# Queue orders, raw-sum gates and bias placement in a two-block post-norm decoder on eight cores

## The chip, the cores and the metric

One Trainium2 chip, all 8 of its cores; each core takes 4 of the 32 sequences and no core talks to another. The metric is the device time in microseconds (us) of the slowest core.

## The reference

Two decoder blocks on x of shape (32, 64, 128), each with a self attention, a cross attention on ctx and a feed-forward part, with a layer norm after each residual sum:

```
x = norm(x + linear_attention(x))             # A: phi(q) (phi(k)^T v), phi = elu + 1
x = norm(x + cross_attention_0(x, ctx))       # B: 16 heads of 8, causal mask
x = norm(x + ffn_0(x))                        # C: 2 shared + 4 routed Relu experts, top 2 of a softmax gate
x = norm(x + self_attention_1(x))             # D: rotary positions, causal mask
x = norm(x + cross_attention_1(ctx, x))       # E: relative bias, key mask
x = norm(x + ffn_1(x))                        # F: last of 8 experts alone, exact Gelu:
#   p = softmax(x @ Wr.T)[:, 7];  y = (gelu(x @ W1[7] + b1[7]) @ W2[7] + b2[7]) * p
```

## The kernel before

A core's 256 tokens are two tiles (t = 0, 1) of 128 tokens, two sequences in each. Everything is unrolled; the order on each engine is the order in which its block in the code issues instructions, written out by hand, and engines meet at semaphores only. So an instruction that waits holds all that its engine's queue has behind it.

A layer's tokens stand in `x_new[n, t]` (tokens in partitions) and, turned by TensorE (`turn_x`) and copied by ScalarE (`take_xT`), in `xT[n, t]` (features in partitions). A layer norm is `collect` and `variance` on VectorE, the deviation on GpSimd (a power of -0.5, `BY_POWER`) or on ScalarE (a logarithm and an exponential, `BY_LOG`), and `normalize` on VectorE.

Attention (`attention_body`, for B, D and E): TensorE projects queries (`project`), multiplies them with masked keys (`scores`); VectorE takes the row maximum over a tile's 16 heads (`maximum`) and subtracts it (`shift`); ScalarE exponentiates; TensorE turns the probabilities (`turn_probs`, `turn_last_probs`), multiplies them with the values (`attend`); VectorE divides (`divide_heads`); TensorE turns the heads, ScalarE copies them (`take_headsT`), and TensorE projects (`project_out`) onto a residual that a matmul with the identity has put into PSUM (`open_out`). B's and D's residual has the output bias added by GpSimd (`add_output_bias`). Layer D's keys and queries are rotated: `open_rotated` puts biases into PSUM, `project_rotated` multiplies, VectorE forms two products and their sum (`rope_products`, `rope_sum`), and the keys are masked head by head by ScalarE (`mask_keys`, KEYS_ACT of 8) and the rest by GpSimd (`mask_turned_keys`).

Layer C runs 24 blocks of 128 hidden columns (`hidden_half` for one tile, `hidden` for both), each activated by ScalarE (`activate`) and multiplied back (`output`), three blocks behind. fp32 matmuls are two passes through TensorE. For experts 3 and 4 (`SPLIT`) VectorE splits weights and x into high and low fp32r halves (`split_weight`, `split_input`), and three single passes take the place of two. GpSimd's `add_key_mask` (two instructions into `rel_keys`) waits for the x halves.

Layer F has 4 blocks. Its router's weight needs eight powers of e for each token, which GpSimd raises (`exponentiate_gate`, base_e to the power of `g_shifted`). Tile 1's logits already come from the sum before the norm, turned (`turned_sum`, `gate_raw`, with a gate whose columns are centred), tile 0's from xT[4] (`gate`). VectorE's `router_maximum`, `router_shift` and `router_weight` are the other steps of the softmax; the last weighting is

```
dve.scalar_tensor_tensor(y_F[:, t, :], acc_bank[NE][t][:, t * D:(t + 1) * D],
                         g_probs[:, t, NR - 1:NR], x_new[:, 4, t, :], ALU.mult, ALU.add)
```

with the output bias in the accumulator already, by TensorE's `open_last` (ones times b2). `keep_busy` matmuls have no use but to occupy TensorE.

Of the kernel before, what the change touches and what calls it, by code (L numbers as in the profile page):

```python
# [9 lines left out]
ALU = mybir.AluOpType  # L10
# [21 lines left out]
TOP_K = 2  # L32
BUCKETS = 32
# [13 lines left out]
KEYS_ACT, MASK_SPLIT = 4, 3  # L47
# [58 lines left out]
def build(nc, x, xT_in, ctxT_in, pack_a, pack_b, pack_c, rows, w_experts, b2_rows, rel_table, key_mask, out):  # L106
    with ExitStack() as ctx:
# [71 lines left out]
        w_hi, w_lo = (sb(n, [P, 2, F], F32R) for n in ("w_hi", "w_lo"))  # L179
        x_hi, x_lo = (sb(n, [P, N], F32R) for n in ("x_hi", "x_lo"))  # L180
        minus_mean, gate_centred, turned_y = sb("minus_mean", [P, P]), sb("gate_centred", [P, NR]), sb("turned_y", [P, P])
# [75 lines left out]
        logits_F = [ps_m[0][:, 0:NR], ps_s[1][1][:, P:P + NR]]  # L257
# [16 lines left out]
        SPLIT = (NS + 1, NS + 2)  # L274
# [47 lines left out]
        def _(pe):  # L322
# [164 lines left out]
            def attend(lay, t, half):  # L487
# [6 lines left out]
                for i in range(half * PAIRS, (half + 1) * PAIRS):  # L494
                    if (t, half, i) == (1, 1, PAIRS + 2):
                        pe.wait_ge(s_probsT[1], lay.tile(1))
                    for b in range(BT):
                        mm = pe.matmul(ps_m[t][batch(b), i * 2 * HV:(i + 1) * 2 * HV], probsT[:, t, i, batch(b)],  # L498
                                       v_heads[lay.name][:, t * BT + b, i, :], start=True, stop=True)
# [7 lines left out]
            def project_out(lay, t):  # L507
                pe.wait_ge(s_headsT, lay.tile(t))
                pe.matmul(y_sum[t], headsT[:, t, :], W(f"{lay.name}_wo"), start=False, stop=True).then_inc(s_y, 1)  # L509

            def open_out(lay, t):
# [4 lines left out]
                pe.matmul(y_sum[t], source[:, tok(t)], ident, start=True, stop=False)  # L516

            def attention_body(lay, following=None):


                n = lay.norm + 1
                turn_probs(lay, 0, 0)
                turn_probs(lay, 0, 1)
                attend(lay, 0, 0)
# [4 lines left out]
                open_out(lay, 0)  # L529
                project_out(lay, 0)  # L530
                attend(lay, 1, 0)
# [5 lines left out]
                elif lay is LAYER_B:  # L537
                    turn_x(1, 0)
                else:
                    open_last(0)  # L540
                turn_heads(lay, 1)
                open_out(lay, 1)
                if lay is LAYER_B:
                    first_tile_C()
                    return
                if lay is LAYER_E:
                    open_turned_sum()
                turn_x(n, 0)
                project_out(lay, 1)
                if following:  # L550
# [5 lines left out]
                    keep_busy(ps_t[0], 1)  # L556
# [4 lines left out]
                else:  # L561
                    turned_sum()
                    gate(1, 0)
                    first_tile_F()

            def gate(f, t):
                pe.wait_ge(s_xT, normed(1 + 3 * f, t))
                n, name = (NE, "C_gate") if f == 0 else (NR, "F_gate")
                to = ps_gate[:, t * NE:(t + 1) * NE] if f == 0 else logits_F[t]
                if f == 0:  # L570
                    pe.wait_ge(s_pc, 16)
# [974 lines left out]
```

## Time and profile before

| | |
|---|---|
| time, median of 3 runs | 87.63 us (87.05 to 87.64) |
| the profiled execution | 87.95 us, span of its slowest core 86.2 us (cores 84.4 to 86.2) |
| TensorE, VectorE, ScalarE, GpSimd busy | 75.6, 59.2, 51.6, 22.9 us |
| weight loads busy (beside matmuls) | 58.4 us |
| granted TensorE clock, mean of the core | 0.996 of full speed |

The span is from the first to the last instruction of the slowest core; the time has 1.75 us more around it. Busy times add up over stages that are bound by different things. In rows PE is TensorE, DVE VectorE, ACT ScalarE, POOL GpSimd, and L with a number is a line of the kernel; a row with x8 merges eight instructions, with the time that they covered together. A tile's name in a row is the program's (numbers left out): ps_s, ps_m and ps_t are PSUM banks, and `shifted` also holds the hidden blocks of C and F.

### The profile page before, as it was taken

The numbers are of one execution on the slowest core, as the hardware profiler recorded it, in microseconds if no ns is written. First come the engines' busy times: TensorE is split into PE (matmuls) and PEld (weight loads), VectorE is DVE, ScalarE is ACT, GpSimd is POOL, SyncE is SP. The second block draws the span as 40 slices with busy tenths as digits, with TensorE's granted clock in tenths as the row PEclk, the third lists the DMA queues.
The fourth block names the chain that finished last, engine by engine and source line by source line (L and its number), as shares of the span: only waits on it lengthen the run. The fifth ranks groups of instructions, "written<-read, shape, count | busy, mean of one in ns | idle before, by whom it ended". The sixth has DMA issues, their size and how long they took to land.

```text
span 86.2 us, 1927 instructions; the slowest of 8 cores (84.4 to 86.2 us)
## 1 busy us (share of the span) xinstructions
PE 75.6 (88%) x702; PEld 58.4 (68%) x702; DVE 59.2 (69%) x168; ACT 51.6 (60%) x137; POOL 22.9 (27%) x32
## 2 busy tenths in 40 slices
PE   5899995969969999999999898889999899989910
PEld 2397653328749999999999796338773348879900
DVE  2213888698842899989506396998874998755770
ACT  4133666759438648756564524699856298837670
POOL 7310106400002029900000043699000000208820
PEclk9999999999999999999999999999999999999998
DMA  0889999999998100000000000000000000000002
GB/s 16 161 205 224 243 271 321 303 316 318 259 141 222 42 4 0 0 0 0 8 0 0 0 0 0 0 0 8 0 0 0 0 0 8 0 0 0 0 4 65
DMA packets 3197, 6.75 MB, mean 78 GB/s; under 512 B 370, under 2 KB 1779, under 8 KB 3188
## 3 DMA queue, kind: packets, MB, share of 16 engines
q1 hardware_dynamic: 2900, 6.44, 28.8%
q10 hardware_dynamic: 288, 0.20, 0.7%
q8 instruction: 5, 0.08, 0.4%
q14 instruction: 4, 0.03, 0.1%
HBM read 6.50 MB, written 0.13 MB: 77 GB/s over the span
## 4 chain that ended last, share of the span: by engine, by line
PE 55%; DVE 21%; ACT 11%; issue 4%; POOL 3%; DMA 3%; ACTq 0%
PE ps_s L643 7%; PE ps_m L498 5%; PE ps_s L609 5%; PE ps_m L643 4%; PE ps_s L457 4%; DMA row<-in_rows 3%; DVE row_max L1118 3%; ACT k_heads_D L849 3%; DVE stats L1058 2%; PE ps_t L471 2%; ACT probs L858 2%; PE ps_m L509 2%; PE ps_s L627 2%; PE ps_t L643 2%; POOL g_exp L1371 2%
## 5 line engine op out<-in xcount | busy, mean ns | idle before, releaser
L898 ACT ACTIVATE shifted<-ps_s,pc 128x128 f32<-128x128 f32 (+1 forms) x44 | 16.5, 395 | 8.9 <-PE ps_s L609 4.9
L1355 POOL TENSOR_TENSOR rstd<-var_eps,minus_half 128x1 f32<-128x1 f32 x6 | 3.4, 565 | 46.6 <-DVE var_eps L1066 46.6
L609 PE MATMUL ps_s<-xT,w_ff 128*128 128x128 f32 x64 | 11.3, 279 | 0.0
L609 PEld LDWEIGHTS ps_s<-xT,w_ff 128*128 128x128 f32 x64 | 9.1, 192 | 0.2 <-ACT shifted L898 0.2
L643 PE MATMUL ps_s<-w_ff,shifted 128*128 128x128 f32 x48 | 8.7, 282 | 0.0
L1118 DVE TENSOR_REDUCE row_max<-ps_s 128x16 f32<-128x1024 f32 x6 | 7.3, 1224 | 1.1 <-PE ps_s L457 0.9
L1132 DVE TENSOR_TENSOR shifted<-ps_s,row_max 128x512 f32<-128x512 f32 x12 | 7.7, 686 | 0.2
L643 PEld LDWEIGHTS ps_s<-w_ff,shifted 128*128 128x128 f32 x48 | 7.1, 191 | 0.2
L471 PEld LDWEIGHTS ps_t<-pa,probs 128*128 128x128 f32 x36 | 3.8, 140 | 4.5 <-ACT probs L858 4.3
L471 PE MATMUL ps_t<-pa,probs 128*128 128x128 f32 x36 | 5.7, 286 | 1.3 <-ACT probs L858 1.1
L858 ACT ACTIVATE probs<-shifted 128x512 f32<-128x512 f32 x9 | 5.5, 629 | 2.0 <-DVE shifted L1132 1.9
L1406 POOL TENSOR_TENSOR rel_keys<-rel,key_neg 128x1024 f32<-128x1024 f32 x2 | 4.7, 2382 | 3.6 <-issue 3.6
L643 PE MATMUL ps_t<-w_ff,shifted 128*128 128x128 f32 x32 | 5.2, 289 | 0.3 <-ACT shifted L898 0.3
L457 PE MATMUL ps_s<-k_heads_B,qT 64*64 64x512 f32 x32 | 4.7, 612 | 0.3
L849 ACT ACTIVATE k_heads_D<-qkT,pa 128x128 f32<-128x128 f32 x8 | 2.7, 393 | 3.7 <-DVE qkT L1113 3.7
L643 PE MATMUL ps_m<-w_ff,shifted 128*128 128x128 f32 x32 | 4.9, 274 | 0.0
L643 PEld LDWEIGHTS ps_t<-w_ff,shifted 128*128 128x128 f32 x32 | 4.3, 190 | 0.7 <-ACT shifted L898 0.6
L643 PEld LDWEIGHTS ps_m<-w_ff,shifted 128*128 128x128 f32 x32 | 4.3, 190 | 0.1
L326 PE MATMUL ps_s<-nothing 128*128 128x512 bf16 x7 | 3.1, 594 | 0.9 <-POOL nothing L1410 0.9
L1073 DVE TENSOR_SCALAR x_new<-ps_m,mean_var,rstd 128x128 f32<-128x128 f32 x6 | 2.4, 408 | 2.1 <-ACT rstd L824 1.3
L1058 DVE BATCH_NORM_STATS2 stats<-ps_m 128x6 f32<-128x128 f32 x6 | 1.8, 299 | 3.0 <-PE ps_m L509 2.8
L877 ACT COPY probsT<-ps_t 128x512 f32<-128x512 f32 x6 | 3.4, 585 | 0.5 <-PE ps_t L471 0.2
(210 smaller groups left out, 178.9 us busy)
## 6 DMA issues: line engine op xcount, KB each, us to landing
w_ff<-in_w_experts SPq DMA_DIRECT2D x7, 512.0 KB, 11.4
pc<-in_pack_c SPq DMA_DIRECT2D x1, 606.0 KB, 9.2
rel<-in_rel_table SPq DMA_DIRECT2D x2, 256.0 KB, 17.0
b<-in_b_rows SPq DMA_DIRECT2D x1, 448.0 KB, 17.2
pb<-in_pack_b SPq DMA_DIRECT2D x1, 289.5 KB, 4.7
pa<-in_pack_a SPq DMA_DIRECT2D x1, 140.0 KB, 3.6
pb<-in_pack_b SPq DMA_DIRECT2D x1, 128.5 KB, 3.8
xT<-in_xT SPq DMA_DIRECT2D x1, 128.0 KB, 2.8
```

The costliest lines, as they stand in the source:

```text
L457: mm = pe.matmul(ps_s[t][half][batch(b), :], q[rows_, batch(b)], k_heads[lay.name][rows_, t * BT + b, :, :], start=False, stop=True, skip_ ...
L471: mm = pe.transpose(ps_t[half][:, i * P:(i + 1) * P], probs[:, t, first:first + 2, :], ident)
L498: mm = pe.matmul(ps_m[t][batch(b), i * 2 * HV:(i + 1) * 2 * HV], probsT[:, t, i, batch(b)], v_heads[lay.name][:, t * BT + b, i, :], start= ...
L609: pe.matmul(h_bank[(mine - 1) % 3][:, tok(t)], w1(expert(f, j), j % FB), xT[:, 1 + 3 * f, tok(t)], start=True, stop=True).then_inc(s_mm1, 1)
L643: pe.matmul(acc_bank[group][t][:, t * D:(t + 1) * D], h[:, (f * C_BLOCKS + j) % RING, tok(t)], w2(e, j % FB), start=first and f == 0 and ( ...
L849: last = act.activation(k_heads["D"][:, t * BT:(t + 1) * BT, i, :], qkT[:, t, 1, :].rearrange("p (b s) -> p b s", b=BT), ACT.Copy, scale=A ...
L858: act.activation(probs[:, t, some, :], shifted[:, t, some, :], ACT.Exp, scale=HD**-0.5 if lay is not LAYER_E else 1.0).then_inc(s_exp, 1)
L898: act.activation(h[:, k % RING, some], bank_[:, some], ACT.Relu if f == 0 else ACT.Gelu, bias=W("C_b1" if f == 0 else "F_b1")[:, j:j + 1]) ...
L1058: dve.bn_stats(stats[:, t, :], y).then_inc(s_stats, 1)
L1118: dve.tensor_reduce(row_max[:, t, :], ps_s_tile[t][:].rearrange("p (h k) -> p h k", k=S), AX.X, ALU.max)\
L1132: dve.tensor_tensor(shifted[:, t, some, :], ps_s[t][half][:].rearrange("p (h k) -> p h k", k=S), row_max[:, t, some].unsqueeze(2).broadcas ...
L1406: pool.tensor_tensor(rel_keys[:, t, :, :], rel[:], key_neg[:, t, :].unsqueeze(1).broadcast_to([P, H, S]), ALU.add)\
```

## The change

- Layer B: tile 0's scores before tile 1's x is turned, with a fill matmul ahead; on ScalarE the context copies for E before tile 1's copy of xT. `open_out` of tile 0 moves ahead: in B behind the second projection, in D to the start of the attention body, in E to the place of a fill matmul.
- Layer C: expert 2 is split into fp32r halves as well; the gate's exponential goes behind the first joint block; tile 0's deviation one activation later, and its turning ahead of the last output.
- Layer D: tile 1's x is turned before `open_rotated(1, 1)`; ScalarE masks two heads before copying it, and three of tile 1's keys in all; GpSimd five, and its bias sums go between its two masks.
- Layer E and F: both tiles' logits from turned raw sums, each deviation multiplied in by `router_shift`; tile 0's powers in two instructions of 5 and 3 columns around tile 1's deviation; tile 1's four blocks in a row into other PSUM places; its last two with their activation bias put into PSUM by TensorE (`open_hidden_last`) and one Gelu of 256 columns; b2 times the router's weight added by VectorE (`weigh`) in place of `open_last`, with tile 1's router steps between tile 0's statistics.

```diff
-KEYS_ACT, MASK_SPLIT = 4, 3
+KEYS_ACT, MASK_SPLIT = (4, 3), 2
+FIRST_EXPS = 5
-        SPLIT = (NS + 1, NS + 2)
+        SPLIT = (NS, NS + 1, NS + 2)
 # TensorE, attention_body(lay)
+                if lay is LAYER_D:
+                    open_out(lay, 0)
                 turn_probs(lay, 0, 0)
                 turn_probs(lay, 0, 1)
+                if lay is LAYER_E:
+                    open_turned_sum(0)
                 attend(lay, 0, 0)
...
                 turn_last_probs(lay)
-                open_out(lay, 0)
                 project_out(lay, 0)
+                if lay is LAYER_E:
+                    turned_sum(0)
                 attend(lay, 1, 0)
                 attend(lay, 1, 1)
...
                 else:
-                    open_last(0)
+                    gate_raw(0)
+                    open_turned_sum(1)
+                    open_hidden_last(2)
                 turn_heads(lay, 1)
...
+            def open_hidden_last(j):
+                pe.wait_ge(s_pc, 16)
+                pe.matmul(hidden_F(j, 1), ident, W("F_b1")[:, j:j + 1].broadcast_to([P, P]), start=j == 2, stop=False,
+                          skip_group_check=True)
 # TensorE, end of layer C
-                for j in range(TOGETHER + 1, C_BLOCKS):
-                    output(0, j, 1)
+                output(0, TOGETHER + 1, 1)
+                output(0, TOGETHER + 2, 1)
+                turn_x(2, 0)
+                output(0, TOGETHER + 3, 1)
 # TensorE, layer F (the old first_tile_F and feed_forward_F fall away)
+                hidden_last(0, 0)
+                hidden_last(1, 0)
+                open_hidden_last(3)
+                gate_raw(1)
+                hidden_last(2, 0)
+                hidden_last(3, 0)
                 output(1, 0, 0)
+                output(1, 1, 0)
                 turn_x(4, 1)
+                output(1, 2, 0)
+                output(1, 3, 0)
+                hidden_last(0, 1)
+                hidden_last(1, 1)
+                hidden_last(2, 1)
+                hidden_last(3, 1)
                 for j in range(F_BLOCKS):
                     output(1, j, 1)
 # TensorE, layer B
             project(LAYER_B, 0)
-            turn_x(0, 1)
+            keep_busy(ps_t[0], 1)
             scores(LAYER_B, 0, 0)
             scores(LAYER_B, 0, 1)
+            turn_x(0, 1)
             project(LAYER_B, 1)
+            open_out(LAYER_B, 0)
 # TensorE, layer D
             open_rotated(1, 0)
+            turn_x(2, 1)
             open_rotated(1, 1)
-            turn_x(2, 1)
 # ScalarE
+            def activate_last_pair():
+                act.wait_ge(s_mm1, step(1, F_BLOCKS - 1, 1))
...
+                act.activation(h[:, first % RING:first % RING + 2, tok(1)],
+                               last_F[:, 0:2 * P].rearrange("p (j n) -> p j n", n=P), ACT.Gelu).then_inc(s_h, 2)
-                        if t and j == TOGETHER + 2:
+                        if t and j == TOGETHER + 3:
                             deviation(2, 0)
+            take_values_E()
+            take_keys_E()
             take_xT(0, 1)
-            take_context_E()
 # VectorE, attention_body: for E, router_maximum(0) and router_shift(0) directly behind normalize(4, 0)
+            def weigh(t, what, residual):
+                dve.scalar_tensor_tensor(y_F[:, t, :], what, g_probs[:, t, NR - 1:NR], residual, ALU.mult, ALU.add)\
+                    .then_inc(s_sum_F, 1)
             def feed_forward_F():
+                for n in range(3):
+                    router_weight(0, n)
+                weigh(0, b2[:, NS + NE, :], x_new[:, 4, 0, :])
+                weigh(0, acc_bank[NE][0][:, 0:D], y_F[:, 0, :])
+                collect(5, 0, y_F[:, 0, :])
+                router_weight(1, 0)
+                variance(5, 0)
+                router_weight(1, 1)
+                router_weight(1, 2)
+                weigh(1, b2[:, NS + NE, :], x_new[:, 4, 1, :])
+                weigh(1, acc_bank[NE][1][:, D:2 * D], y_F[:, 1, :])
+                collect(5, 1, y_F[:, 1, :])
+                variance(5, 1)
 # GpSimd
-            for t in range(T):
-                mask_turned_keys(t)
+            mask_turned_keys(0)
             add_output_bias(LAYER_D)
+            mask_turned_keys(1)
...
-            for t in range(T):
-                deviation(4, t)
-            exponentiate_gate()
+            deviation(4, 0)
+            exponentiate_gate(0, slice(0, FIRST_EXPS))
+            deviation(4, 1)
+            exponentiate_gate(0, slice(FIRST_EXPS, NR))
+            exponentiate_gate(1, slice(0, NR))
             deviation(5, 0)
```

(Lines that begin with # name the engine and are not in the code; waits of VectorE's layer F are left out.)

## Rows read from the trace of the kernel before

**Rows 1.** The page: TensorE's busy time, and the chain that ended last by engine.

```profile
PE 75.6 (88%) x702; PEld 58.4 (68%) x702; DVE 59.2 (69%) x168; ACT 51.6 (60%) x137; POOL 22.9 (27%) x32
...
PE 55%; DVE 21%; ACT 11%; issue 4%; POOL 3%; DMA 3%; ACTq 0%
```

**Rows 2.** Timeline at layer B's scores: start, us, engine, line, operation [idle before <- releaser].

```profile
14.10 0.37 ACT L841 ACTIVATE qT<-ps_m,pb 128x128 f32<-128x128 f32 x1 [0.17 <-PE ps_m L406]
...
14.65 0.33 PE L391 MATMUL ps_m<-pa,x_new 128*128 128x128 f32 x1 [0.58 <-DVE x_new L1073]
...
16.09 1.23 DVE L1118 TENSOR_REDUCE row_max<-ps_s 128x16 f32<-128x1024 f32 x1 [0.74 <-PE ps_s L457]
...
16.87 1.19 PE L457 MATMUL ps_s<-k_heads_B,qT 64*64 64x512 f32 x8
...
18.55 1.22 DVE L1118 TENSOR_REDUCE row_max<-ps_s 128x16 f32<-128x1024 f32 x1
```

**Rows 3.** Chain that ended last, expert layer: start, us, engine, tile, line.

```profile
33.99 0.43 PE ps_s L627 x2
...
36.84 0.12 PE ps_s L623
```

**Rows 4.** Timeline of VectorE and GpSimd in the expert layer.

```profile
28.49 0.42 DVE L1235 CAST w_hi<-w_ff 128x512 fp32r<-128x512 f32 x1
...
28.94 0.69 DVE L1237 TENSOR_TENSOR w_lo<-w_ff,w_hi 128x512 fp32r<-128x512 f32 x1
...
31.76 4.73 POOL L1406 TENSOR_TENSOR rel_keys<-rel,key_neg 128x1024 f32<-128x1024 f32 x2 [3.63 <-issue]
...
34.30 2.54 DVE L1254 SCALAR_TENSOR_TENSOR y_C<-b_sum,x_new 128x128 f32<-128x128 f32 x2
...
38.88 2.19 DVE L1259 SCALAR_TENSOR_TENSOR y_C<-b,g_weights,y_C 128x128 f32<-128x128 f32 x8
...
45.28 0.61 DVE L1259 SCALAR_TENSOR_TENSOR y_C<-ps_s,g_weights,y_C 128x128 f32<-128x128 f32 x2 [2.20 <-PE ps_s L643]
```

**Rows 5.** Timeline at the start of layer D.

```profile
51.09 0.34 DVE L1073 TENSOR_SCALAR x_new<-y_C,mean_var,rstd 128x128 f32<-128x128 f32 x1
...
51.26 1.09 POOL L1396 TENSOR_TENSOR k_heads_D<-qkT,pa 128x512 f32<-128x512 f32 x1 [0.48 <-DVE qkT L1113]
...
51.80 0.69 DVE L1113 TENSOR_TENSOR qkT<-rotating 128x128 f32<-128x128 f32 x1
...
51.81 0.27 PE L391 MATMUL ps_t<-pa,x_new 128*128 128x128 f32 x1
...
54.62 1.28 ACT L849 ACTIVATE k_heads_D<-qkT,pa 128x128 f32<-128x128 f32 x4 [1.94 <-DVE qkT L1113]
...
54.66 1.05 POOL L1396 TENSOR_TENSOR k_heads_D<-qkT,pa 128x512 f32<-128x512 f32 x1 [2.32 <-DVE qkT L1113]
...
55.69 1.19 POOL L1381 TENSOR_SCALAR xT_bias<-xT,pc 128x128 f32<-128x128 f32 x2
```

**Rows 6.** Timeline of the tail, layer E's end and layer F.

```profile
75.62 0.40 DVE L1073 TENSOR_SCALAR x_new<-ps_m,mean_var,rstd 128x128 f32<-128x128 f32 x1
...
77.76 0.55 POOL L1355 TENSOR_TENSOR rstd<-var_eps,minus_half 128x1 f32<-128x1 f32 x1 [2.33 <-DVE var_eps L1066]
...
77.79 0.23 DVE L1218 TENSOR_SCALAR g_shifted<-ps_m,g_max 128x8 f32<-128x8 f32 x1
...
78.27 3.26 POOL L1371 TENSOR_TENSOR g_exp<-base_e,g_shifted 128x8 f32<-128x8 f32 x2
...
80.59 0.35 DVE L1294 SCALAR_TENSOR_TENSOR y_F<-ps_t,g_probs,x_new 128x128 f32<-128x128 f32 x1
...
81.03 1.11 PE L643 MATMUL ps_t<-w_ff,shifted 128*128 128x128 f32 x8
...
82.25 0.35 DVE L1294 SCALAR_TENSOR_TENSOR y_F<-ps_t,g_probs,x_new 128x128 f32<-128x128 f32 x1
```

**Rows 7.** Costliest groups, shapes apart: the activation of 256 columns, busy, mean ns.

```profile
L898 ACT ACTIVATE shifted<-ps_s,pc 128x256 f32<-128x256 f32 x12 | 5.7, 473 | 3.2 <-PE ps_s L625 2.6 <-PE ps_s L627 0.5
```

## What I predict, and from what

> **What bounds the kernel now.** First the page's busy totals, then the chain that ended last. TensorE is busy for 88% of the span, but holds only 55% of that chain [rows 1]: in the attention layers and in the tail the chain passes from engine to engine, and a queue order that lets one of them start earlier is worth its whole wait. Only in the expert layer (C) is it one run of matmuls, so there an edit is worth its TensorE time and nothing else. So each part is priced in its own stage, from the timelines of these stages, read for what a queue's next instruction stands behind. The profiled execution took 87.95 us, 86.2 of span and 1.75 around it, 0.32 above the median of the runs (87.63). I sum within the span and take the result off the median; about 0.9 us (1%) is what a measurement of this kernel tells from no change.
>
> **Layer B's first scores (gain 0.40).** Tile 0's queries are ready at 14.10 + 0.37 = 14.47, but the scores stand behind the turning of tile 1's x, which waits for VectorE and ends at 14.65 + 0.33 = 14.98; the row maximum follows at 16.09 [rows 2]. With the scores ahead they start at 14.52, take 1.19 as tile 1's do from a standing start, end at 15.71, and the maximum starts 0.36 earlier. Tile 1 pays: its turning comes after these scores, and its ScalarE copy, now behind the context copies, at 16.0; projection (0.5), query copy (0.37) and scores (1.19) then end at 18.42, and its maximum starts at 18.44 for 18.55, 0.11 earlier. Down to the output projection the chain runs through tile 0's heads, and the residual's matmul there, some 0.2, is issued beforehand, in TensorE's idle time. I carry 0.40; the bounds are 0.11 (if tile 1 sets the end) and 0.45. The fill matmul behind the projection hides under the query copy.
>
> **Expert layer (gain 0.31).** Expert 2's four blocks went as two fp32 passes, 0.43 together; split in high and low halves they are three of 0.12 [rows 3], so 4 x 0.08 = 0.31. The price is one more split on VectorE, 0.42 for the cast and 0.69 for the difference [rows 4], some 1.1 before the x halves. Those were done by 31.76, when GpSimd's mask sums (which wait for them) began; with 0.40 earlier and 1.1 later that is 32.4, and the first split block wants them at 33.99 - 0.40 - 0.43 = 33.2 [rows 3]. The start of y_C, which these GpSimd instructions hold up, ends at about 37.5 for 36.84; the eight bias sums end at 41.8 for 41.07, and VectorE then waited 2.20 for expert 4 [rows 4]. The lateness ends there and costs nothing; without that slack it would cost 0.7. The gate's exponential goes one block later on ScalarE, with VectorE far from needing it.
>
> **Into layer D (gain 0.45).** The deviation of tile 0 now waits for one more activation, some 0.2 more, but its turning goes ahead of the last output: about 0.1 gained at the first key sum. Tile 1's turning moves ahead of two opening matmuls, and ScalarE masks two heads instead of three before the copy: the turning starts when x_new is there (51.09 + 0.34 less 0.1), at 51.4 for 51.81 [rows 5], and what follows it is 0.39 earlier. Tile 1's keys then cost ScalarE three heads, not four: 1.28 becomes 0.96; GpSimd takes five for four, 1.05 becomes 1.31 and is now the later of the two, at 55.6, so tile 1's scores gain 0.36. ScalarE reaches the value copies 0.7 earlier, and the first exponential gains 0.6. Behind these, ScalarE's seed copy ahead of the heads' copy keeps some, so 0.45 at the projection; bounds 0.35 and 0.6. The bias sums (1.19), moved ahead of GpSimd's second mask, run in its idle time: they need tile 1's x (52.0) and are through by 53.6, the mask is wanted at 54.2; later than that, they would delay it one for one. The held query sum of 51.80 (0.69, ending at 52.49 as GpSimd's mask ends, 52.35) stays held as now.
>
> Layer E's front stays as it is: tile 0's opening and raw sum take the time that the residual leaves, and ScalarE's copy of the sum precedes a table load with some 0.25 to spare; 0 to 0.1 lost, I take 0.
>
> **The tail (loss 0.49).** Before, both gates' powers follow tile 1's deviation: GpSimd 77.76, then 3.26 for the two powers from 78.27, and the last weighting on VectorE stands at 82.25, when TensorE too is just done (81.03 + 1.11) [rows 6]. Now tile 0's logits come from raw sums, so its maximum and shift follow x_new of tile 0 (75.62): with 0.35 until the next can start, 0.2 for the maximum, 0.23 for the shift and a hand-over, GpSimd starts at 76.5. A price for five or three columns is not in the trace; its ends are the deviation's one column, 0.55, and eight columns, 1.63 [rows 6]; on the line through them 1.18 and 0.86. So five columns to 77.7, tile 1's deviation to 78.2 (as before), three to 79.05, the second tile's eight to 80.7, 0.85 earlier than 81.53.
>
> TensorE's part is shorter too: the four blocks of tile 1 in a row end about 80.35, two activations and one of 256 columns, 0.47 [rows 7], at 81.0, and the last outputs at 81.8 for 82.14. The biases were two pairs of passes in TensorE's stream, and two such open the activation bias: even. On VectorE they become two instructions with both inputs in SBUF, and that decides. In layer C such instructions stood beside GpSimd's tensor_tensor: the two starts of y_C took 2.54 together, though eight like them took 2.19 with GpSimd idle; the first got through only as GpSimd's second instruction ended, 36.49 [rows 4]. The query sum of layer D did the same [rows 5]. The weighting of today, with one input in PSUM, took 0.35 beside the running power [rows 6].
>
> Tile 0's bias weighting comes 0.67 after its power (as 80.59 after 79.90), at 79.7, inside the second power. If that holds it as in rows 4, it ends at 80.7 + 0.14, and tile 0's last weighting stands at 80.87. From there to tile 1's was 1.66 (80.59 to 82.25); with tile 1's sum ahead of the statistics' hand-over 1.5, and its bias another 0.37: 82.74 against 82.25, so 0.49 lost. Unheld, tile 1's sum waits for 80.7 and the steps behind it take 1.2, to 81.91: 0.34 gained. No row puts such an instruction beside a power. The Trainium skill (SBUF — State Buffer, SBUF: two separate sides) says that VectorE with two SBUF inputs and a GpSimd instruction that reads SBUF exclude each other for the whole instruction, whatever the operation. By that the tail loses 0.49, and without it the tail would gain 0.34. I take the loss, since the nearest rows are the same instruction type with another operation.
>
> Sum: 0.40 + 0.31 + 0.45 - 0.49 = 0.67 earlier, 87.63 - 0.67 = 86.96.
>
> **Rivals.** *The power doesn't hold VectorE.* For it: router steps and statistics ran undisturbed beside it today; but they read one SBUF input. 0.40 + 0.31 + 0.45 + 0.34 = 1.50, so 86.13. *A power costs the same whatever its columns* (the slower end). Then tile 0's pieces cost 1.63 each, the second power ends at 81.9, and the held chain puts the last weighting at 83.96, 1.71 late: 1.16 - 1.71 = -0.55, so 88.18. The sum turns negative once the two pieces take over 2.7 together, where I have 2.04. Against it: one column took 0.55 [rows 6]. The Trainium skill (GPSIMD Engine Reference, Elementwise — side-by-side cycle accounting) gives a tensor_tensor about 2.6 cycles an element behind a dispatch for each instruction. By that, an estimate, eight columns would be nearly all fixed price, and this rival true; the rows of one and eight columns differ threefold, and the measurement decides. *Tile 1 governs layers B and D*: gains of 0.11 and 0.35 there, so 0.67 - 0.39 = 0.28, and 87.35; for it, tile 1's scores gain little in B; against it, the chain runs through tile 0 from row maximum to heads.
>
> **How the numbers follow.** Forecast 0.62, no hold 0.20, tile 1 governs 0.11, flat power 0.07. The forecast's own range, from the bounds of B and D, E's 0.1 and the pieces (0.55 to 1.63, most of it near the line), is 86.5 to 87.5. Faster than 86.75: 0.3 of the forecast's chance and nearly all of the second case, 0.40; above 88.5 only part of the flat power and what I haven't seen, 0.05; 0.55 between. The range takes in the no-hold case and tile 1's: 85.9 to 87.7, leaving out the flat power and the ends of the others.
>
> **What would show it.** Row maximum of layer B 0.36 earlier; three passes of 0.12 in expert 2's blocks and mask sums begun 0.7 later; tile 1's x copy in D 0.4 earlier than the stage before it; the five-column power near 1.18; the first bias weighting in the tail lasting or waiting some 1.1 and ending with the second power. A bias weighting of 0.35 there means the no-hold case. The prediction fails if the two pieces take over 2.7, or if tile 1's exponentials close the chain in B.

## The result, and the profile after

The changed kernel takes 86.62 us (median; 86.23 to 87.23) where the kernel before takes 87.63. The ratio is 0.9892, with a 95% interval of 0.9848 to 0.9935, so 0.6 to 1.3 us are gained; the forecast was 0.67 (86.96). Its profiled execution took 87.23 us with a span of 84.6 (cores 83.6 to 84.6), against 87.95 and 86.2. The rest of each lies around the span (2.63 and 1.75 us). The mean granted clock is 1.000 on the core shown after and 0.996 on the one before, the level of 2.4 GHz in both. Before, a core at 0.987 has the same stretches as the one at 0.996, within 0.04 us, so the clock explains nothing here.

A comparison of spans mixes in how late a core's first rows arrive: tile 0's first x_new starts at 12.49 us in the trace before and at 12.12 in the one after, although nothing ahead of it changed, and over all cores and runs between 10.7 and 13.8. So I compare stretches between marks on VectorE, the same in every kernel. From that x_new to the last one of the program it is 71.32 us before and 70.12 after: 1.20 gained. Each entry is the median of the eight cores, in us; the cores of these two kernels agree within 0.04. In the experiments further down single cores wait longer, by up to 1.0, in one of the first two stretches. The traces of undo_turn1 and no_pair are of slow executions, in which one core is late at the first mark (13.67 and 13.79), ahead of every stretch.

```
stretch                                        before  after  gained  forecast
first x_new -> last statistics of layer B       14.28  13.95    0.33    0.40
-> first statistics of layer C                  20.07  19.77    0.30    0.31
-> first statistics of layer D                  15.29  14.63    0.66    0.45
-> layer E: tile 0's reciprocal                 10.07  10.07    0.00    0
-> layer E: tile 1's reciprocal                  2.94   3.13   -0.19    0
-> last weighting of layer F (the tail)         7.13   7.03    0.10   -0.49
-> last x_new                                    1.55   1.55    0.00    0
sum                                             71.32  70.12    1.20    0.67
```

The sum came out 0.53 above the forecast, made up of misses in both directions: the tail by 0.59 and layer D by 0.21 to the good, layer E by 0.19 and layers B and C by 0.08 to the bad. In the page of the kernel after, TensorE's part of the chain that ended last grew and that of every other engine but GpSimd fell or stayed [rows 1]:

```profile
PE 76.1 (90%) x711; PEld 59.0 (70%) x711; DVE 60.6 (72%) x172; ACT 51.5 (61%) x136; POOL 23.7 (28%) x33
...
PE 61%; DVE 19%; ACT 9%; POOL 5%; issue 4%; ACTq 0%; DVEq 0%; POOLq 0%
```

*Layer B* [rows 2]. The timeline after, at the first scores (start, us, engine, line, operation, idle time before and what ended it): the scores start 0.05 behind the query copy, and the turning of tile 1's x comes behind them.

```profile
13.74 0.37 ACT L877 ACTIVATE qT<-ps_m,pb 128x128 f32<-128x128 f32 x1 [0.17 <-PE ps_m L416]
...
14.16 1.19 PE L467 MATMUL ps_s<-k_heads_B,qT 64*64 64x512 f32 x8 [0.24 <-ACT qT L877]
...
15.28 0.33 PE L401 MATMUL ps_m<-pa,x_new 128*128 128x128 f32 x1
15.38 1.23 DVE L1166 TENSOR_REDUCE row_max<-ps_s 128x16 f32<-128x1024 f32 x1 [0.40 <-PE ps_s L467]
...
18.21 1.23 DVE L1166 TENSOR_REDUCE row_max<-ps_s 128x16 f32<-128x1024 f32 x1 [0.28 <-PE ps_s L467]
```

Tile 0's maximum stands 3.26 behind x_new for 3.60: 0.34 earlier. Tile 1's is 6.09 behind it for 6.06, so it gained nothing (0.11 was forecast), and layer B ended 0.33 earlier all the same: its end goes by tile 0.

*Expert layer* [rows 3, 4]. Timeline of VectorE and GpSimd after; the third split stands ahead of the halves of x, and the mask sums, which wait for these, start at 32.13. That is 20.01 behind the first x_new, for 19.27 before: 0.74 later, where 0.7 was forecast. The last line is of the kernel before: VectorE's weightings of expert 3, with a wait ahead of them.

```profile
30.38 0.69 DVE L1284 TENSOR_TENSOR w_lo<-w_ff,w_hi 128x512 fp32r<-128x512 f32 x1
...
32.13 4.76 POOL L1467 TENSOR_TENSOR rel_keys<-rel,key_neg 128x1024 f32<-128x1024 f32 x2 [4.70 <-issue]
...
34.69 2.56 DVE L1301 SCALAR_TENSOR_TENSOR y_C<-b_sum,x_new 128x128 f32<-128x128 f32 x2
...
44.29 0.61 DVE L1306 SCALAR_TENSOR_TENSOR y_C<-ps_s,g_weights,y_C 128x128 f32<-128x128 f32 x2 [1.78 <-PE ps_s L680]
```

```profile
42.47 0.61 DVE L1259 SCALAR_TENSOR_TENSOR y_C<-ps_m,g_weights,y_C 128x128 f32<-128x128 f32 x2 [0.88 <-PE ps_m L643]
```

The starts of y_C are held by the mask sums as before, and end 0.78 later against the first x_new (25.13 for 24.35). The lateness is gone sooner than forecast: the wait of 0.88 ahead of expert 3 has vanished, and the weightings of expert 3 already end 0.21 earlier than before (30.38 for 30.59). The wait ahead of expert 4, 2.20 before, is still 1.78.

*Layer D* [rows 5]. Timeline after: tile 1's turning starts 0.40 behind x_new's start (0.72 before), ScalarE masks three heads of tile 1 in 0.99 (four in 1.28 before), GpSimd five in 1.26 (four in 1.05), and the bias sums run between GpSimd's two masks.

```profile
49.85 0.34 DVE L1121 TENSOR_SCALAR x_new<-y_C,mean_var,rstd 128x128 f32<-128x128 f32 x1
50.01 1.08 POOL L1457 TENSOR_TENSOR k_heads_D<-qkT,pa 128x512 f32<-128x512 f32 x1 [0.29 <-DVE qkT L1161]
...
50.25 0.33 PE L401 MATMUL ps_t<-pa,x_new 128*128 128x128 f32 x1
...
51.08 1.22 POOL L1442 TENSOR_SCALAR xT_bias<-xT,pc 128x128 f32<-128x128 f32 x2
...
53.12 0.99 ACT L885 ACTIVATE k_heads_D<-qkT,pa 128x128 f32<-128x128 f32 x3 [1.65 <-DVE qkT L1161]
53.17 1.26 POOL L1457 TENSOR_TENSOR k_heads_D<-qkT,pa 128x640 f32<-128x640 f32 x1 [0.86 <-DVE qkT L1161]
```

*Layer E and the tail* [rows 6]. Timeline after, from the end of layer E: first TensorE's extra product of the raw sum (L606) ahead of tile 1's attention (L508), then the powers on GpSimd, then the weightings (y_F).

```profile
72.19 0.39 PE L606 MATMUL ps_s<-headsT,pc 128*128 128x128 f32 x2
...
72.50 1.11 PE L508 MATMUL ps_m<-v_heads_E,probsT 128*64 128x18 f32 x32
...
75.10 1.18 POOL L1432 TENSOR_TENSOR g_exp<-base_e,g_shifted 128x5 f32<-128x5 f32 x1 [1.36 <-DVE g_shifted L1262]
...
76.29 0.55 POOL L1417 TENSOR_TENSOR rstd<-var_eps,minus_half 128x1 f32<-128x1 f32 x1
...
76.81 2.46 POOL L1432 TENSOR_TENSOR g_exp<-base_e,g_shifted 128x3 f32<-128x3 f32 x2
...
78.34 0.35 DVE L1337 SCALAR_TENSOR_TENSOR y_F<-b,g_probs,x_new 128x128 f32<-128x128 f32 x1
...
79.03 1.40 PE L680 MATMUL ps_t<-w_ff,shifted 128*128 128x128 f32 x8
...
79.28 0.38 ACT L942 ACTIVATE shifted<-ps_s 128x256 f32<-128x256 f32 x1
79.39 0.14 DVE L1270 TENSOR_REDUCE g_sum<-g_exp 128x1 f32<-128x8 f32 x1
...
80.23 0.35 DVE L1337 SCALAR_TENSOR_TENSOR y_F<-b,g_probs,x_new 128x128 f32<-128x128 f32 x1
80.69 0.35 DVE L1337 SCALAR_TENSOR_TENSOR y_F<-ps_t,g_probs,y_F 128x128 f32<-128x128 f32 x1
```

The row to look at first is 78.34: VectorE's bias weighting, both inputs in SBUF, stands inside GpSimd's powers (76.81 to 79.27) and takes 0.35. It isn't held.

### The profile page after: what moved, and what is told of

Same layout as the page of the kernel before. It is cut to its first block, busy times and chain, and to the rows that moved or that the text cites. A ratio compares the mean times of both kernels' runs of the same rounds, so it can differ in the third digit from the quotient of the medians.

```text
span 84.6 us, 1956 instructions; the slowest of 8 cores (83.6 to 84.6 us)
## 1 busy us (share of the span) xinstructions
PE 76.1 (90%) x711; PEld 59.0 (70%) x711; DVE 60.6 (72%) x172; ACT 51.5 (61%) x136; POOL 23.7 (28%) x33
## 4 chain that ended last, share of the span: by engine, by line
PE 61%; DVE 19%; ACT 9%; POOL 5%; issue 4%; ACTq 0%; DVEq 0%; POOLq 0%
PE ps_s L467 7%; PE ps_s L680 7%; PE ps_s L627 6%; PE ps_m L680 4%; PE ps_m L508 4%; PE ps_s L336 3%; DVE row_max L1166 3%; PE ps_t L481 3%; PE ps_m L520 3%; POOL g_exp L1432 2%; DVE x_new L1121 2%; PE ps_m L416 2%; DVE stats L1106 2%; DVE y_F L1337 2%; PE ps_s L660 2%
## 5 line engine op out<-in xcount | busy, mean ns | idle before, releaser
L934 ACT ACTIVATE shifted<-ps_s,pc 128x128 f32<-128x128 f32 (+1 forms) x40 | 15.3, 399 | 7.8 <-PE ps_s L627 3.5
L627 PE MATMUL ps_s<-xT,w_ff 128*128 128x128 f32 x48 | 8.5, 275 | 0.0
L627 PEld LDWEIGHTS ps_s<-xT,w_ff 128*128 128x128 f32 x48 | 6.9, 192 | 0.0
L660 PE MATMUL ps_s<-x_hi,w_hi 128*128 128x256 f32 x12 | 4.4, 364 | 0.0
L1432 POOL TENSOR_TENSOR g_exp<-base_e,g_shifted 128x5 f32<-128x5 f32 (+2 forms) x3 | 3.6, 1225 | 1.4 <-DVE g_shifted L1262 1.4
```

The lines of the kernel that those rows point to most:

```text
L627: pe.matmul(h_bank[(mine - 1) % 3][:, tok(t)], w1(expert(0, j), j % FB), xT[:, 1, tok(t)], start=True, stop=True).then_inc(s_mm1, 1)
L660: pe.matmul(to, w_hi[:, n, block_], x_hi[:], start=True, stop=False)
L934: act.activation(h[:, k % RING, some], source, ACT.Relu if f == 0 else ACT.Gelu, bias=W("C_b1" if f == 0 else "F_b1")[:, j:j + 1]).then_in ...
L1432: pool.tensor_tensor(g_exp[:, t, some], base_e[:, t, some], g_shifted[:, t, some], ALU.pow)\
```

## The experiments

Each kernel is the changed one with the edit shown. The stretches, in us (medians of eight cores; E1 is from tile 0's to tile 1's reciprocal in layer E; the stretches to tile 0's, 10.07, and to the last x_new, 1.55, are the same in all). undo_turn0, undo_turn1, undo_keys, no_pair and power_64 have one or two times each, too few for a ratio, and are read by their stretches alone:

```
kernel               to B     to C     to D    E1      tail    first to last x_new
before              14.28    20.07    15.29    2.94    7.13    71.32
after               13.95    19.77    14.63    3.13    7.03    70.12
undo_early_scores   14.28    19.77    14.63    3.12    7.03    70.45
undo_third_split    13.95    20.07    14.63    3.13    7.40    70.80
third_split_filled  13.96    20.07    14.63    3.13    7.04    70.44
undo_D              13.95    19.77    15.29    3.13    7.03    70.78
undo_turn0          13.95    19.77    14.87    3.13    7.03    70.38
undo_turn1          13.95    19.77    14.79    3.13    7.03    70.30
undo_keys           13.95    19.77    15.00    3.13    7.03    70.50
undo_raw0           13.95    19.77    14.63    2.91    7.82    70.70
no_pair             13.95    19.77    14.63    3.12    7.03    70.13
bias1_pe            13.95    19.77    14.63    3.12    6.88    69.99
bias1_single        13.95    19.77    14.62    3.12    6.85    69.94
power_64            13.95    19.77    14.67    3.12    7.04    70.16
```

**undo_early_scores.**

```
 project(LAYER_B, 0)
-keep_busy(ps_t[0], 1)
+turn_x(0, 1)
 scores(LAYER_B, 0, 0)
 scores(LAYER_B, 0, 1)
-turn_x(0, 1)
...
-take_values_E(); take_keys_E(); take_xT(0, 1)
+take_xT(0, 1); take_values_E(); take_keys_E()
```

> The changed kernel, with tile 1's transpose of layer B put back ahead of tile 0's scores and ScalarE's copy of it back ahead of its copies of layer E's values and keys. My theory: the early scores are worth what the two traces differ by in that stretch. From tile 0's x_new of the first layer to the first statistics of layer B's output it was 10.84 us before and is 10.51 us after; with the old order it should be about 10.84 again, and the program about 0.3 us slower than the changed one. Rival, tile 1 governs: tile 1's row maximum stood 6.06 us behind that x_new before and 6.09 after, so layer B's end does not move with tile 0's scores; then the stretch up to the last statistics of layer B (14.28 before, 13.96 after) stays at 13.96.

Measured: 14.28 in the first stretch, 10.84 to tile 0's first statistics, tile 1's maximum at 6.06; ratio to before 0.9945 (0.9898 to 0.9991). The edit is worth 0.33, and tile 1 doesn't govern: its maximum came 0.03 earlier here and layer B still ended 0.33 later.

**undo_third_split**, and **third_split_filled**.

```
-SPLIT = (NS, NS + 1, NS + 2)
+SPLIT = (NS + 1, NS + 2)
```

> The changed kernel with only two of layer C's routed experts split in high and low parts, as before; the first routed expert is multiplied in full. My theory: the three-pass products of one more expert save 0.3 us. From the last statistics of layer B's output to layer C's last weighted sum of tile 0 it was 19.68 us before and is 19.38 after; it should be 19.68 again and the program 0.3 us slower. Rival: the gain of that stretch came from the gate's exponential moved on ScalarE and VectorE's wait ahead of the last expert sets the stretch anyway: then it stays at 19.38.

Measured: 20.07, the 0.30 as expected. But the ratio is 1.0016 (0.9983 to 1.0048), and the tail, which the edit doesn't touch, is 0.37 longer. The timeline's last two weightings in this kernel, 0.82 apart for 0.46:

```profile
80.59 0.35 DVE L1337 SCALAR_TENSOR_TENSOR y_F<-b,g_probs,x_new 128x128 f32<-128x128 f32 x1
81.41 0.35 DVE L1337 SCALAR_TENSOR_TENSOR y_F<-ps_t,g_probs,y_F 128x128 f32<-128x128 f32 x1 [0.47 <-DVE y_F L1337]
```

TensorE's outputs ended at 79.39 + 1.40 = 80.79, as far ahead of where the weighting would have stood as in the kernel after; nothing on another engine is late. The second kernel is the same with two clears of a tile that nothing reads:

```
 dve.memset(v_ones[:, :, :, HD:], 1.0)
+for i in range(2):
+    dve.memset(unused[:, i:i + 1], 0.0)
```

> Undoing the third split cost 0.30 us in layer C, as forecast, and 0.37 more that no edit of it explains: on all eight cores the last weighting of the tail stood 0.82 us behind the one before it, where every other run shows 0.46. The undo makes VectorE's program two instructions shorter. This kernel is that undo with two clears of one column on VectorE, in a tile that nothing reads, ahead of the first layer's work, so that VectorE's program is as long as the changed kernel's again. My theory: the 0.37 hangs on where the weighting stands in VectorE's program, so it goes: from tile 1's last reciprocal of layer E to the last weighting 7.03 us, not 7.40, while layer C stays 0.30 longer (20.07 from its first to its last statistics of tile 0). Rival: the two-part split changes something that the tail waits for; then 7.40 stays.

Measured: layer C 20.07 still, tail 7.04, ratio 0.9897 (0.9859 to 0.9936). The same two weightings are 0.46 apart again:

```profile
80.23 0.35 DVE L1338 SCALAR_TENSOR_TENSOR y_F<-b,g_probs,x_new 128x128 f32<-128x128 f32 x1
80.69 0.35 DVE L1338 SCALAR_TENSOR_TENSOR y_F<-ps_t,g_probs,y_F 128x128 f32<-128x128 f32 x1
```

So the third split is worth 0.30, and 0.37 of that undo's loss hangs on two instructions more or fewer in VectorE's program ahead of the weighting. Why is not shown. The traces do record transfers of instructions: on all eight cores one of 8 KB (queue q14) starts within 0.2 of tile 1's bias weighting in the kernel after and in the filled one, and 0.66 to 0.82 behind the start of the late weighting in undo_third_split. So it moved with the edit, but none runs within the wait itself, and for which engine it is isn't recorded. The Trainium skill (Runtime: NRT & Kernel Launch, Instruction fetch mechanics) says that an engine's instructions are fetched in blocks while it works, and that the price of passing from block to block is mostly hidden; if it was such a passage, it cost 0.37 here.

**undo_D, undo_turn0, undo_turn1, undo_keys.** All of layer D's front (undo_D has the three parts below together), and its three parts:

```
 output(0, TOGETHER + 2, 1)            # undo_turn0
-turn_x(2, 0)
 output(0, TOGETHER + 3, 1)
+turn_x(2, 0)
-if t and j == TOGETHER + 3:
+if t and j == TOGETHER + 2:
...
-turn_x(2, 1)                          # undo_turn1
 open_rotated(1, 1)
+turn_x(2, 1)
...
-KEYS_ACT, MASK_SPLIT = (4, 3), 2      # undo_keys
+KEYS_ACT, MASK_SPLIT = (4, 4), 3
...
 mask_turned_keys(0)
-add_output_bias(LAYER_D)
 mask_turned_keys(1)
+add_output_bias(LAYER_D)
```

> The changed kernel with layer D's front as before: tile 0's transpose after the last output block, tile 1's transpose behind the last bias products, four of eight head masks on ScalarE in both tiles, GpSimd's bias add behind both masks. My theory: these moves are worth 0.66 us, by the traces (from layer C's last weighted sum of tile 0 to layer D's first output statistics 15.67 us before, 15.01 after), of which I had forecast 0.45: the stretch should be about 15.67 and the program about 0.66 us slower. Rival, part of it comes from elsewhere (the early output opening ahead of the transposes of the probabilities, which this kernel keeps): then the stretch is about 15.4, 0.45 us back.

> The changed kernel with only tile 1's turning in layer D put back behind the last two opening products; tile 0's turning, the split of the head masks and GpSimd's order stay as changed. All moves of layer D together were worth 0.66 us. My theory: tile 0's early turning is worth 0.4 of it (its copy stands 0.40 earlier in the changed kernel) and tile 1's the rest, 0.26: from layer C's first to layer D's first statistics 14.63 + 0.26 = 14.9. Rival, as I had forecast: tile 1's turning carries nearly all, 0.4 or more: 15.0 to 15.3. Second rival, the spread of the masks carries what tile 0's turning doesn't: then 14.63 stays.

> The changed kernel with only tile 0's turning in layer D put back behind the last output block, and ScalarE's deviation one activation earlier; the rest of layer D stays as changed. I had forecast 0.1 for this move. Theory: it is worth more, 0.3 to 0.4, since tile 0's copy stood 0.40 earlier in the changed kernel: 14.63 + 0.35 = 15.0 from layer C's to layer D's first statistics. Rival, the forecast's size: 14.73.

> The changed kernel with layer D's head masks shared out as before (four of eight on ScalarE in each tile, three of them ahead of tile 1's copy) and GpSimd's bias sums behind both its masks; both turnings stay as changed. All moves of layer D are worth 0.66 us, tile 1's turning alone 0.16. Theory: what is left, 0.50, is mostly the masks: from layer C's to layer D's first statistics 14.63 + 0.3 or more. Rival: it is mostly tile 0's early turning, and this stretch stays within 0.1 of 14.63.

Measured: all together 15.29, the whole 0.66 back (15.67 in the terms of the expectation; ratio 0.9943, 0.9916 to 0.997); so the early output opening, which undo_D keeps, is worth nothing in this stretch. Tile 0's turning alone is worth 0.24, tile 1's 0.16, the masks with GpSimd's order 0.37. For tile 0 the 0.24 lies between my 0.35 and the forecast's 0.1, and neither is right; for tile 1 I expected 0.26, and the forecast had the larger part of the gain there. The three sum to 0.77, so they overlap by 0.11. The rows of undo_keys, and behind them one of the kernel after, show where its 0.37 comes from:

```profile
50.96 0.24 ACT L864 COPY xT<-ps_t 128x128 f32<-128x128 f32 x1
...
54.51 1.19 POOL L1442 TENSOR_SCALAR xT_bias<-xT,pc 128x128 f32<-128x128 f32 x2
...
55.76 1.15 ACT L894 ACTIVATE probs<-shifted 128x512 f32<-128x512 f32 x2
55.95 0.30 PEld L528 LDWEIGHTS ps_m<-pa,xT_bias 128*128 128x128 f32 x2 [0.81 <-POOL xT_bias L1442]
```

```profile
55.70 0.30 PEld L528 LDWEIGHTS ps_m<-pa,xT_bias 128*128 128x128 f32 x2 [0.81 <-issue]
```

Counted from layer C's first statistics (45.95 here, 45.85 in the kernel after), ScalarE's copy of tile 1's x is 0.24 later, behind three masked heads for two, and the first exponential 0.41 later, with tile 1's fourth head ahead of it. The bias sums behind both masks add nothing: TensorE's weight load for the output opening now comes behind them, but it stands 1.16 behind the load of tile 1's scores in both kernels (54.79 and 55.95; 54.54 and 55.70), after the same 0.81 of idle time.

**undo_raw0.**

```
-open_turned_sum(0); turned_sum(0); gate_raw(0)    # TensorE
-take_turned_sum(0)                                # ScalarE
+pe.matmul(logits_F[0], xT[:, 4, tok(0)], W("F_gate"), ...)   # after turned_sum(1)
...
 deviation(4, 0)                                   # GpSimd
-exponentiate_gate(0, slice(0, FIRST_EXPS))
 deviation(4, 1)
-exponentiate_gate(0, slice(FIRST_EXPS, NR))
+exponentiate_gate(0, slice(0, NR))
 exponentiate_gate(1, slice(0, NR))
```

(Banks and waits are left out, and VectorE's maximum and shift for tile 0, which go back behind tile 1's statistics.)

> The changed kernel with tile 0's last gate taken from the normalized rows again, as before: the extra product on TensorE, its copy on ScalarE and the split power are gone, GpSimd takes tile 1's deviation first and then two powers of eight columns. My theory: the extra product costs attention E 0.2 us (from tile 0's to tile 1's reciprocal 3.12 us after, 2.94 before: should be 2.92 here), and the early power of five columns is worth more than that behind it: the two powers of eight columns take 3.26 us from the end of tile 1's deviation on, so the last weighting starts 7.6 us behind tile 1's reciprocal where it is 7.03 now; in sum 0.4 us slower. Rival, TensorE's blocks and the Gelu set the end, not the powers: then the last weighting stays at 7.03 behind the reciprocal, and the kernel is 0.2 us faster than the changed one.

Measured: 2.91 and 7.82 (2.92 and 7.6 were expected), so 0.22 back in layer E and 0.79 lost behind it; ratio 0.9966 (0.9928 to 1.0005). GpSimd and the last weighting in this kernel's timeline:

```profile
77.75 3.26 POOL L1431 TENSOR_TENSOR g_exp<-base_e,g_shifted 128x8 f32<-128x8 f32 x2
...
82.43 0.35 DVE L1336 SCALAR_TENSOR_TENSOR y_F<-ps_t,g_probs,y_F 128x128 f32<-128x128 f32 x1
```

The powers end at 81.01 and the weighting stands 1.42 behind that, as it does in the kernel after (79.27 and 80.69). With this edit undone, the powers set the end; the raw sums of tile 0 are worth 0.57 net.

**power_64.** One instruction more on GpSimd, whose result is read by nothing:

```
 pool.wait_ge(s_key_neg, 1)
+pool.tensor_tensor(trial[:], trial_base[:], minus_half[:].broadcast_to([P, 64]), ALU.pow)
 for t in range(T):
     pool.tensor_tensor(rel_keys[:, t, :, :], rel[:], ..., ALU.add)
```

> The changed kernel with one power of 64 columns more on GpSimd, ahead of its two mask sums in layer C; its result is read by nothing. By the line through the powers of 1, 3, 5 and 8 columns it should take about 10.3 us and run from 32.2 to 42.5, over VectorE's sum of two biases, its two starts of y_C and its eight bias sums, all with two inputs in SBUF. First theory: a power doesn't hold VectorE, whatever its size. Then these take 0.29, some 0.6 and 2.2 us, as beside an idle GpSimd, where the mask sums held the first three for 5.0 in all. Second theory: a GpSimd instruction that reads SBUF holds such VectorE instructions for its whole length, and the tail's weighting escaped because its power had only 8 columns: then the sum of biases ends with the power, at 42.5, and layer C ends 3 us or more later.

Measured, in the timeline of layer C:

```profile
32.14 10.53 POOL L1467 TENSOR_TENSOR trial<-trial_base,minus_half 128x64 f32<-128x64 f32 x1 [4.69 <-issue]
...
32.20 0.39 DVE L1297 TENSOR_TENSOR b_sum<-b 128x128 f32<-128x128 f32 x1
32.62 0.49 DVE L1302 SCALAR_TENSOR_TENSOR y_C<-b_sum,x_new 128x128 f32<-128x128 f32 x2
...
37.22 2.19 DVE L1307 SCALAR_TENSOR_TENSOR y_C<-b,g_weights,y_C 128x128 f32<-128x128 f32 x8
```

The power runs from 32.14 to 42.67 and holds none of them for its length: the same instructions that the mask sums hold for 5.0 us take 0.39 and 0.49, and the eight bias sums 2.19, as beside an idle GpSimd [rows 4]. The sum of two biases starts 0.06 behind the power and takes 0.10 more than the 0.29 that I expected, so a hold of that size at a power's start isn't ruled out. So it wasn't because the tail's power was short that the weighting got through. What this run can't tell apart is the operation and the columns that GpSimd reads: 64 here, 1024 in each mask sum, 512 in layer D's mask that held the query sum [rows 5]. The program is as fast as the changed one (87.24 in one run; 70.16 for 70.12): the mask sums, now 42.64 to 47.31, hold nothing that matters. Layer C's stretch stays at 19.77 although its starts of y_C are through 4 us earlier, so their lateness in the changed kernel costs nothing.

**no_pair.** Tile 1's last two blocks activated one by one, in two banks.

```
-open_hidden_last(2); open_hidden_last(3)
...
-for j in range(F_BLOCKS - 2):
+for j in range(F_BLOCKS):
     activate(1, j, t=1)
-activate_last_pair()
```

> The changed kernel with the last two blocks of tile 1 activated one by one, each with its bias, as before; the two products that lay the bias into the bank ahead of them are gone. My theory: the powers on GpSimd set the end and two activations of 0.36 follow each other in 0.26, so the last weighting stays within 0.1 us of 7.03 behind tile 1's last reciprocal. Rival: the shared activation spares the last outputs one activation, and without it the weighting comes 0.2 to 0.36 later.

Measured: 7.03, unchanged to 0.01. The shared activation is worth nothing in the changed kernel.

**bias1_pe**, and **bias1_single**, which has no_pair's edit as well.

```
 output(1, 1, 1)
+pe.matmul(acc_bank[NE][1][:, D:2 * D], ones, b2[:, NS + NE, :], start=False, stop=False, ...)
 output(1, 2, 1)
...
-weigh(1, b2[:, NS + NE, :], x_new[:, 4, 1, :])
-weigh(1, acc_bank[NE][1][:, D:2 * D], y_F[:, 1, :])
+weigh(1, acc_bank[NE][1][:, D:2 * D], x_new[:, 4, 1, :])
```

> The changed kernel with tile 1's output bias of the last layer on TensorE again, as one product of a row of ones between the second and the third of its last four output products; VectorE's bias weighting of tile 1 is gone, that of tile 0 stays. My theory: TensorE is just as late as VectorE (its last product ends 0.26 us ahead of the last weighting), so the 0.46 that VectorE saves is mostly lost to the product of 0.2 and to the hand-over: the last weighting stays within 0.15 of 7.03 us behind tile 1's last reciprocal. Rival: VectorE's steps alone set the end; then it comes 0.25 to 0.45 earlier, at 6.6 to 6.8.

> The changed kernel with two of its edits undone: tile 1's output bias on TensorE again and the last two blocks activated one by one. Each alone moved the last weighting by -0.15 and by 0.00 us. With the bias on TensorE the last weighting followed TensorE's last product by 0.1 and that waited for the shared activation. Theory: without the shared activation TensorE can go on 0.2 earlier, and VectorE's own steps (tile 1's gate weight is there 0.3 ahead of the weighting) leave room for it, so 6.88 becomes 6.6 to 6.7 behind tile 1's last reciprocal. Rival: TensorE's blocks as such set the end, with the two opening products gone from a time in which it waits anyway: then 6.88 stays.

Measured: 6.88 (0.15 gained; ratio 0.9849, 0.9789 to 0.9909) and 6.85 (0.9856, 0.9833 to 0.9878). My 6.6 to 6.7 for the second was wrong. The last weighting now waits for TensorE, here in bias1_single:

```profile
79.95 0.61 PE L681 MATMUL ps_t<-w_ff,shifted 128*128 128x128 f32 x4
...
80.67 0.35 DVE L1340 SCALAR_TENSOR_TENSOR y_F<-ps_t,g_probs,x_new 128x128 f32<-128x128 f32 x1 [0.31 <-PE ps_t L681]
```

Tile 1's bias costs less on TensorE than on VectorE, by 0.15 to 0.18. In the traces bias1_single is the fastest of all kernels here (69.94 for 70.12); by time its interval overlaps with that of the changed kernel.

## Why the prediction was right or wrong

**Layer B: 0.40 forecast, 0.33 shown** by the traces and by the undo. Right in the mechanism; the 0.36 at the row maximum was 0.34. What I had added for the residual's opening didn't come: undo_early_scores keeps the early opening and stands at 14.28, as before.

**Expert layer: 0.31 forecast, 0.30 shown**, and the lateness on VectorE cost nothing, as forecast. It ended in the wait ahead of expert 3 and not, as I had it, in the one ahead of expert 4.

**Layer D: 0.45 forecast, 0.66 shown.** The mis-sized term is the last step, in which ScalarE's seed copy was to keep some of the first exponential's 0.6. That exponential moved 0.70 (56.94 to 55.25, with the 0.99 that the stage began earlier taken off), and 0.66 of it reached the projection. The sizes of the parts were off too: tile 0's turning 0.24 for 0.1, tile 1's 0.16 by itself, and tile 1's copy stands 0.51 earlier against the stage (4.77 for 5.28 behind layer C's first statistics) where I had 0.39. GpSimd's bias sums ended at 52.30, and the mask was wanted at 53.1, so the slack was there as forecast.

**Layer E: 0 forecast, with a bound of 0.1; 0.19 lost.** The step that failed is that the extra sum takes the time that the residual leaves. The table load was no trouble. But the product takes 0.31 of TensorE's stream (72.19 to 72.50), and between tile 0's projection and tile 1's attention only 0.09 of that was free: without the product the stretch is 2.91 instead of 3.13.

**The tail: 0.49 lost by the forecast, 0.10 gained in fact.** The step that failed is that tile 0's bias weighting would be held by the running power, as the starts of y_C are held by the mask sums. The nearest row was the same instruction type with another operation and 1024 columns, and it didn't carry over: 0.35 at 78.34, undisturbed. power_64 shows that it is no matter of the power's time; whether the operation or the few columns decide stays open. With that the rule of the Trainium skill (SBUF — State Buffer, SBUF: two separate sides), by which two SBUF inputs on VectorE and a GpSimd instruction that reads SBUF exclude each other, holds for the mask sums (2.46 and 2.56 for instructions of 0.39 and 0.49) and fails for powers of 8 and 64 columns. The rival without the hold had the mechanism right and its size too large, 0.34: it let the steps behind the powers take 1.2, and they take 1.42 (79.27 to 80.69), because the weightings, each waiting for the one before, start 0.46 apart and not 0.37, tile 1's sum starts 0.12 behind the power, with the statistics ahead of it in VectorE's queue, and from that sum to the bias weighting it is 0.84 (79.39 to 80.23), with tile 0's variance in between, where the same steps took 0.65 before (81.60 to 82.25).

The other sizes of the tail held. The three powers of the kernel after, in the view of that tile's instructions (shortest, median and longest in ns):

```profile
L1432 POOL TENSOR_TENSOR g_exp<-base_e,g_shifted x3: 857/1175/1643, 75.1 to 77.6; 128x5 f32<-128x5 f32 x1, 128x3 f32<-128x3 f32 x1, 128x8 f32<-128x8 f32 x1
```

Three, five and eight columns cost 0.86, 1.18 and 1.64, as the line through one and eight had it, so the flat power is ruled out, and the powers ended 5.61 behind tile 1's reciprocal, where the forecast had 5.58. The shared activation took 0.38 where I had 0.47 [rows 7].

**Tile 1 governs B and D**: wrong for B by undo_early_scores. For D it isn't decided: tile 1's turning carries 0.16 by itself, and 0.66 came where the rival had 0.35.

The time, 86.62, fell between the forecast and the rival without a hold (86.13): the forecast gave the tail 0.59 and layer D 0.21 too little, and layer E 0.19 and B and C 0.08 too much. That it lies inside the forecast's own range (86.5 to 87.5) is luck, since the step that gave the tail its sign failed and the miss in E made up for a part; the wider range had the case without a hold in it.

## What to carry to other kernels

Whether VectorE is held beside GpSimd has to be read from a row with the same operation and a like number of columns on GpSimd, not only the same instruction type; a trial instruction in an idle stretch settles it in one run. An extra product is free only where TensorE has a gap at that very place, so look at what the next product waits for, not at the stage's idle time. And after an edit that takes instructions out, look at stretches that it doesn't touch: two instructions fewer brought a wait of 0.37 us into the tail here.

## What the runs showed of the hardware

- GpSimd powers of 8 and 64 columns held no VectorE instruction with two SBUF inputs for their length: 0.35 beside one of 1.64 us, 0.39 and 0.49 beside one of 10.53, against 2.46 and 2.56 beside two mask sums of 1024 columns and 2.38 us each.
- The price of a power goes by its columns: 0.55 us for one, 0.86 for three, 1.18 for five, 1.64 for eight, 10.53 for 64; some 0.16 a column above the first.
- VectorE's last weighting stood 0.37 us later when its program was two instructions shorter, on all eight cores, and two clears near the program's start took that away.
- Between marks the stretches repeat within 0.04 us from core to core and run to run, but for single cores with up to 1.0 more in layers B and C, while the start of a core's first x_new varies from 10.7 to 13.8. Effects of 0.15 can be read between marks that the program's time doesn't resolve.
